# An attention and expert kernel: transposing the probability tiles on VectorE in 32x32 blocks and placing the blocks by DMA, in the place of TensorE transposes and PSUM copies

## The chip, the cores and the metric

The kernel runs on one core of a Trainium2 chip. The metric is the device time of one execution in microseconds (us), the median of the runs shown. TensorE (PE in the profile), VectorE (DVE), ScalarE (ACT) and GpSimd (POOL) each run their own instructions in order and wait for each other on semaphores; SyncE (SP) issues the DMAs.

## The reference: what is computed

One transformer layer in float32 on 8 batches of 512 tokens with 128 channels. The attention has 16 heads and three branches; the cost lies in the two causal ones, which share their queries and use different keys and values:

```python
def _attn(q, k, v, causal):
    scale = 1.0 / math.sqrt(q.shape[-1])
    s = jnp.einsum('bhqd,bhkd->bhqk', q, k) * scale
    if causal:
        Tq, Tk = (s.shape[-2], s.shape[-1])
        mask = jnp.tril(jnp.ones((Tq, Tk), dtype=bool))
        s = jnp.where(mask, s, jnp.finfo(s.dtype).min)
    return jnp.einsum('bhqk,bhkd->bhqd', jax.nn.softmax(s, axis=-1), v)
...
a1 = _attn(q, k1, v1, causal=True)
a2 = _attn(q, ks, vs, causal=False)
a3 = _attn(q, kw, vw, causal=True)
out = g[:, 0] * a1 + g[:, 1] * a2 + g[:, 2] * a3
out = out.transpose(0, 2, 1, 3).reshape(B, T, N_HEAD * V_HEAD)
return out @ w_proj
```

The branch a2 looks at 32 selected tokens. After the attention come a layer norm, a router over 64 experts (its choice needs each expert's scores sorted over all tokens) and the experts' gated MLPs.

## The kernel before

The attention is a loop over the 8 batches (the middle six in a hardware loop), with four passes each, one for every group of four heads. The text calls them passes 0 to 3 of a batch (g in the code). A pass has 16 slots (u in the code): slot u treats query tile u // 4 (128 queries) and head u % 4, both causal branches at once (a = 0, 1). A slot of query tile qt has qt + 1 key tiles of 128 for each branch, so the tiles that it works on are 128 x 256, 512, 768 or 1024 elements.

The work on one slot's tile goes through the engines in this order, and every engine's list is written out by hand:

- TensorE: `scores` writes the two branches' scores to PSUM (bank pairs alternate by slot, so it can be one or two slots ahead).
- VectorE: `row_max` (L1425). ScalarE: `exponentials` (L630), which also gives the sum. VectorE: `one_over` (L1434) at the start of the next slot. GpSimd: `normalise` (L424), in place in the tile `prob`.
- TensorE: `turn` (L936), two slots later: one 128x128 transpose for each key tile and branch, to PSUM banks 4 and 5. VectorE: `turned_out` (L1444) copies the result to `pTe` or `pTo` (even or odd query tile).
- TensorE: `weigh_values` (L953), once for a query tile when its four heads are turned: 8 (qt + 1) matmuls into bank 6. After the last query tile ScalarE copies the sum out (`att_out`, attT), TensorE projects it (`project`, L963) and VectorE adds it to the residual (`add_share`, L1452).

VectorE's slot is written as one_over(u-1), row_max(u), turned_out(u-2), then whatever else stands in this slot. Around this, the slots of a pass hold the preparation of the next pass (queries, keys and values of the next four heads: `q_in`, `k_in`, `tq_in`, `tk_in`, `v3_in`, `v1_in`, the rotary embedding on VectorE and GpSimd, and the selected branch), and parts of other batches: in pass 0 the layer norm and router of the batch before, from pass 1 on the 45 steps of the sort of its scores (`presort`, L1800 and L1801, spread by the table `presorts`), in pass 2 the layer norm of the next batch, in pass 3 the search for its 32 selected tokens. SP has little to do in these loops: three DMAs for a batch.

## Time and profile before

| | |
|---|---|
| median of 3 runs | 2495.28 us (2491.68 to 2496.5) |
| profiled execution, first to last instruction | 2490.8 us |
| attention passes, about | 82 to 1917 us of it |
| sort, choice and experts behind them | 1917 to 2491 us |
| TensorE busy | 2184.3 us |
| VectorE busy | 1938.4 us |
| ScalarE busy | 1108.8 us |
| GpSimd busy | 903.2 us |
| TensorE's transposes of prob, L936 | 361.3 us busy |
| VectorE's copies of them, L1444 | 418.2 us busy |

The span of 2490.8 us is from the first to the last instruction of one execution; the runs' median lies 4.5 us above it. Busy time of TensorE overlaps from one matmul to the next, so sums over groups are above what the engine's time line holds, and idle time matters only where the end of the run hangs on it.

### The profile page before, as it was taken

To read this page: it belongs to the slowest core of one execution; us is meant where nothing else is said; L and a number is where in the kernel's file an instruction comes from. 1 tells how busy PE (TensorE), PEld (TensorE's weight loads), DVE (VectorE), ACT (ScalarE), POOL (GpSimd) and SP (SyncE) were. 2 spreads that over 40 slices of the span, in tenths; PEclk is the share of its full clock that TensorE was granted. 3 is DMA by queue.
4 is the path that set the end of the run, shared out by engine and by line. 5 is a ranking of instruction groups with operands and counts; after the bars stand their busy time and mean duration, and the time that the engine had idled before them with its cause. 6 is when DMAs were issued, how large, how long until landed. Compare 5 with 4: busy or idle time off the path is not lost.

```text
span 2490.8 us, 47441 instructions
## 1 busy us (share of the span) xinstructions
PE 2184.3 (88%) x16176; PEld 1470.7 (59%) x16176; DVE 1938.4 (78%) x4182; ACT 1108.8 (45%) x3106; POOL 903.2 (36%) x753
## 2 busy tenths in 40 slices
PE   4899999999999999999999999999997003999999
PEld 3566666666666666666666666666664002666665
DVE  4578779978987898789879978988887997555554
ACT  2455555555555555555455545555553000222222
POOL 1354444444544454444444444545453000000000
PEclk9899999999999999999999999999998555999999
DMA  3000000000000000000000000000001200000000
GB/s 103 1 2 1 2 8 2 1 4 8 2 1 4 8 2 3 6 4 1 4 8 1 1 4 8 2 1 4 8 2 38 90 0 4 11 8 12 10 9 9
DMA packets 17821, 24.50 MB, mean 10 GB/s; under 512 B 4336, under 2 KB 11248, under 8 KB 17328
## 3 DMA queue, kind: packets, MB, share of 16 engines
q1 hardware_dynamic: 17584, 21.48, 3.1%
q8 instruction: 131, 2.15, 0.4%
q14 instruction: 106, 0.87, 0.1%
HBM read 13.87 MB, written 6.03 MB: 8 GB/s over the span
## 4 chain that ended last, share of the span: by engine, by line
PE 58%; DVE 27%; issue 10%; POOL 2%; ACT 2%; DVEq 0%; DMA 0%; SPq 0%; POOLq 0%; ACTq 0%
PE banks L920 14%; PE banks L936 8%; PE banks L953 5%; PE banks L1248 4%; PE banks L1225 4%; PE banks L1227 4%; PE banks L838 3%; DVE nmax L1425 3%; DVE pTe L1444 3%; PE banks L842 2%; DVE pTo L1444 2%; POOL prob L424 2%; PE banks L849 2%; DVE qT L1800 2%; DVE qT L1801 1%
## 5 line engine op out<-in xcount | busy, mean ns | idle before, releaser
L424 POOL TENSOR_TENSOR prob<-prob,rec 128x768 f32<-128x768 f32 (+3 forms) x480 | 621.5, 1295 | 550.7 <-DVE rec L1434 550.6
L630 ACT ACTIVATE prob<-banks,nmax 128x384 f32<-128x384 f32 (+3 forms) x960 | 507.2, 535 | 429.0 <-DVE nmax L1425 427.3
L1425 DVE TENSOR_REDUCE nmax<-banks 128x2 f32<-128x768 f32 (+3 forms) x512 | 417.3, 815 | 99.3 <-PE banks L922 97.8
L936 PEld LDWEIGHTS banks<-cst,prob 128*128 128x128 f32 x2496 | 286.9, 143 | 186.0 <-issue 109.5
L936 PE MATMUL banks<-cst,prob 128*128 128x128 f32 x2496 | 361.3, 277 | 37.5 <-DVE pTe L1444 16.9
L920 PE MATMUL banks<-k3T,qT 128*128 128x128 f32 (+3 forms) x1024 | 390.1, 463 | 0.0
L920 PE MATMUL banks<-k1T,qT 128*128 128x128 f32 (+3 forms) x1024 | 372.8, 446 | 16.3 <-issue 16.1
L1444 DVE COPY pTo<-banks 128x512 f32<-128x512 f32 (+1 forms) x256 | 243.4, 951 | 73.4 <-PE banks L936 71.9
L430 POOL TENSOR_TENSOR qk<-ra,rb 128x512 f32<-128x512 f32 x128 | 173.7, 1357 | 277.6 <-DVE rb L1310 277.6
L922 PE MATMUL banks<-maskb,identb 128*128 128x128 bf16 x1024 | 225.1, 220 | 0.0
L769 ACT ACTIVATE pTe<-banks,bup 128x512 f32<-128x512 f32 x128 | 88.0, 687 | 298.9 <-PE banks L1225 298.9
L1752 DVE SCALAR_TENSOR_TENSOR pTe<-banks,bgt,pTe 128x512 f32<-128x512 f32 x128 | 95.9, 749 | 145.2 <-PE banks L1227 145.2
L920 PEld LDWEIGHTS banks<-k3T,qT 128*128 128x128 f32 x1024 | 155.6, 192 | 87.9 <-issue 71.5
L1444 DVE COPY pTe<-banks 128x256 f32<-128x256 f32 (+1 forms) x256 | 174.8, 683 | 35.5 <-PE banks L936 34.9
L920 PEld LDWEIGHTS banks<-k1T,qT 128*128 128x128 f32 x1024 | 161.1, 191 | 56.4 <-issue 30.7
L630 ACT ACTIVATION_READ_ACCUMULATOR prob<-banks,nmax 128x1 f32 x960 | 191.4, 199 | 0.0
L922 PEld LDWEIGHTS banks<-maskb,identb 128*128 128x128 bf16 x1024 | 101.1, 99 | 101.7 <-issue 61.1
L1248 PEld LDWEIGHTS banks<-wide,pTe 128*128 128x128 f32 x1024 | 134.0, 192 | 43.5 <-issue 39.4
L838 PE MATMUL banks<-wide,nqT 96*128 96x512 f32 x256 | 148.2, 663 | 0.9 <-ACT k1n L548 0.8
L1248 PE MATMUL banks<-wide,pTe 128*128 128x128 f32 x1024 | 135.1, 275 | 0.5 <-DVE pTe L1760 0.5
L1225 PE MATMUL banks<-pTo,wide 128*128 (+1 forms) x256 | 133.1, 602 | 0.0
L1207 PE MATMUL banks<-cnt,cst 128*128 128x15 f32 (+1 forms) x26 | 7.9, 382 | 142.2 <-DVE cnt L1659 131.8
(256 smaller groups left out, 3566.9 us busy)
## 6 DMA issues: line engine op xcount, KB each, us to landing
x2dram<-attT SPq DMA_DIRECT2D x8, 256.0 KB, 2.0
pTo<-x2dram SPq DMA_DIRECT2D x1, 2048.0 KB, 9.6
prob<-prob SPq DMA_DIRECT2D x48, 32.0 KB, 1.8
wide<-in_w_up SPq DMA_DIRECT2D x1, 1024.0 KB, 11.6
wide<-in_w_gt SPq DMA_DIRECT2D x1, 1024.0 KB, 13.5
out_x<-xn SPq DMA_DIRECT2D x4, 256.0 KB, 2.3
out_x<-sq SPq DMA_DIRECT2D x4, 256.0 KB, 2.3
score_dram<-probT SPq DMA_DIRECT2D x7, 128.0 KB, 2.3
```

The source lines that it names most:

```text
L424: pool.tensor_tensor(p, p, rec[:, u % 2].unsqueeze(2).to_broadcast([P, 2, span(u)]), ALU.mult)\
L430: pool.tensor_tensor(qk[:, t % 2, :, KVL:KVL + ROPE], ra[:], rb[:], ALU.add).then_inc(rope_sum.sem, 1)
L630: ins = act.activation(probs(u)[:, a], score_tiles(u)[:, a], ACT.Exp, bias=nmax[:, u % 2, a:a + 1], accum_out=den[:, u % 2, a:a + 1])
L838: pe.matmul(side_b, nqT[:, tile(t)], wq[:, gn * HPG * HD:(gn + 1) * HPG * HD], start=True, stop=True)\
L920: pe.matmul(out_[:, a], qT[:, par, h, tile(qt)], keys[:, 0:W], start=True, stop=False, skip_group_check=True)
L922: mm = pe.matmul(out_[:, a, tile(qt)], identb[:], maskb[:], start=False, stop=True, skip_group_check=True)
L936: mm = pe.transpose(turn_tiles(u)[:, a, tile(kb)], probs(u)[:, a, tile(kb)], ident)
L953: mm = pe.matmul(bank(6)[h * VD:(h + 1) * VD, tile(qt)], v13[:, g % 2, a, kb, h], turned_tile(qt)[:, h, a, tile(kb)], start=False, stop=(a ...
L1225: pe.matmul(bank(s), wup[:, m * P:(m + 1) * P], x2nT[:, cols], start=True, stop=True)\
L1248: mm = pe.matmul(bank(6)[:, t * C:(t + 1) * C], hT[:, n % 2, t * P:(t + 1) * P], wdn[:, m * C:(m + 1) * C], start=False, stop=(m == HT - 1 ...
L1425: dve.tensor_reduce(nmax[:, u % 2], score_tiles(u), AX.X, ALU.max, negate=True).then_inc(maxed.sem, 1)
L1444: dve.tensor_copy(turned_tile(qt)[:, h, :, 0:span(u)], turn_tiles(u))\
```

## The change

`turn` and `turned_out` are gone. VectorE's new `flip` transposes every 32x32 block of a slot's tile by itself, from `prob` in SBUF to a new buffer `flipE` or `flipO` in SBUF. When the four heads of a query tile are flipped, SP's new `move` copies the blocks to where they belong across the partitions: 16 DMAs for a query tile, one for each pair of 32-partition quarters, each of 32 partitions and 1, 2, 3 or 4 KB in a partition. `weigh_values` waits for the last of them.

Since this takes longer, `weigh_values` of a query tile stands four slots later than before: query tiles 0 and 1 in slots 10 and 14, and 2 and 3 in slots 2 and 6 of the next pass. `att_out` moves from slot 3 to slot 7, `weigh_selected` and `project` from slots 5 and 4 to slot 8, `add_share` from slot 5 to slot 9. The layer norm of the finished batch moves from slots 5 to 10 to slots 10 to 15 of pass 0, its router from pass 0 to slots 3 to 7 of pass 1, and the sort follows by a new table. Bank 5 takes the small products that stood in bank 3 and partly in bank 7, bank 4 the projection. The values `v13` get four buffers. The scratch space for DMAs issued by GpSimd is made smaller; the kernel has none of these.

```diff
-        v13 = sb("v13", [P, 2, 2, TT, HPG, VD])
+        v13 = sb("v13", [P, NG, 2, TT, HPG, VD])
...
-        pTe = sb("pTe", [P, HPG, 2, (TT - 1) * P])
-        pTo = sb("pTo", [P, HPG, 2, TT * P])
+        pTe = sb("pTe", [P, P // SQ, HPG * 2 * (TT - 1), SQ])
+        pTo = sb("pTo", [P, P // SQ, HPG * 2 * TT, SQ])
+        flipE = sb("flipE", [P, P // SQ, HPG * 2 * (TT - 1), SQ])
+        flipO = sb("flipO", [P, P // SQ, HPG * 2 * TT, SQ])
...
+            def move(it, qt):
+
+                sp.wait_ge(flipped.sem, flipped.at(it, (qt + 1) * HPG))
+                for i in range(P // SQ):
+                    for j in range(P // SQ):
+                        sp.dma_start(turned_tile(qt)[j * SQ:(j + 1) * SQ, i], flipped_tile(qt)[i * SQ:(i + 1) * SQ, j])\
+                            .then_inc(moved[qt].sem, 16)
...
-            def turn(it, u, start=False):
-                pe.wait_ge(normed.sem, normed.at(it, u + 1))
...
-                for a in range(2):
-                    for kb in range(u // HPG + 1):
-                        mm = pe.transpose(turn_tiles(u)[:, a, tile(kb)], probs(u)[:, a, tile(kb)], ident)
-                mm.then_inc(turned.sem, 1)
...
             def weigh_values(it, g, qt):
-                pe.wait_ge(pT_ready.sem, pT_ready.at(it, (qt + 1) * HPG))
+                pe.wait_ge(moved[qt].sem, moved[qt].at(it, moved[qt].per))
...
                     scores(it, b, g, u, start)
+                    if u == 8 and not start:
+                        pe.wait_ge(att_ready.sem, att_ready.at(it - 1, 1))
+                        weigh_selected(it)
+                        project(it - 1, (g - 1) % NG)
...
-                    if u >= 2:
-                        turn(it, u - 2, start)
-                    elif not start:
-                        turn(it - 1, NU + u - 2)
                     if u % HPG == 2:
-                        if u >= 6:
-                            weigh_values(it, g, (u - 6) // HPG)
+                        if u >= 10:
+                            weigh_values(it, g, (u - 10) // HPG)
                         elif not start:
-                            weigh_values(it - 1, g + 1, TT - 1)
-                    if u == 5:
-                        weigh_selected(it, start)
+                            weigh_values(it - 1, (g - 1) % NG, (u + 6) // HPG)
...
-            def turned_out(it, u, first=False):
+            def flip(it, u, first=False):
+
                 qt, h = divmod(u, HPG)
-                dve.wait_ge(turned.sem, turned.at(it, u + 1))
+                n = 2 * (qt + 1)
+                dve.wait_ge(normed.sem, normed.at(it, u + 1))
                 if h == 0:
                     if qt >= 2:
-                        dve.wait_ge(summed.sem, summed.at(it, qt - 1))
+                        dve.wait_ge(moved[qt - 2].sem, moved[qt - 2].at(it, moved[qt - 2].per))
                     elif not first:
-                        dve.wait_ge(summed.sem, summed.at(it - 1, qt + 3))
-                dve.tensor_copy(turned_tile(qt)[:, h, :, 0:span(u)], turn_tiles(u))\
-                    .then_inc(pT_ready.sem, 1)
+                        dve.wait_ge(moved[qt + 2].sem, moved[qt + 2].at(it - 1, moved[qt + 2].per))
+                if h == HPG - 1 and qt >= 2:
+                    dve.wait_ge(summed.sem, summed.at(it, qt - 1))
+                elif h == HPG - 1 and not first:
+                    dve.wait_ge(summed.sem, summed.at(it - 1, qt + 3))
+                dve.transpose(flipped_tile(qt)[:, :, h * n:(h + 1) * n],
+                              probs(u).rearrange("p a (k j r) -> p j (a k) r", j=P // SQ, r=SQ))\
+                    .then_inc(flipped.sem, 1)
...
             1: [0, 0, 0, 0, 0, 0, 0, 0, 0, 2, 2, 2, 2, 2, 2, 2],
```

On VectorE this is the start of pass 0 in the hardware loop, slots 0 and 1, before the change (ISA and REGISTER_ALU rows are bookkeeping):

```order
L1434 RECIPROCAL rec<-den 128x2
L1420 ISA
L1424 REGISTER_ALU
L1425 TENSOR_REDUCE nmax<-banks 128x2
L1444 COPY pTo<-banks 128x1024
L1434 RECIPROCAL rec<-den 128x2
L1420 REGISTER_ALU
L1425 TENSOR_REDUCE nmax<-banks 128x2
L1444 COPY pTo<-banks 128x1024
```

The same place after the change:

```order
L1434 RECIPROCAL rec<-den 128x2
L1420 ISA
L1424 REGISTER_ALU
L1425 TENSOR_REDUCE nmax<-banks 128x2
L1450 STREAM_TRANSPOSE flipO<-prob 128x4x256
L1434 RECIPROCAL rec<-den 128x2
L1420 REGISTER_ALU
L1425 TENSOR_REDUCE nmax<-banks 128x2
L1447 ISA
L1450 STREAM_TRANSPOSE flipO<-prob 128x4x256
```

Each copy from PSUM has become one transpose from SBUF of the same number of elements, in the same slot; nothing else moved here.

On TensorE this is slot 5 of pass 1 before the change, between its scores and those of slot 6 (L936 is `turn`, L945 `weigh_selected`, L849 and L854 the preparation of the next pass):

```order
L849 MATMUL banks<-cst,qk 128x128 x4
L936 MATMUL banks<-cst,probx 128x128 x2
L945 MATMUL banks<-p2T,vsd 128x512
L854 MATMUL banks<-cst,qk 128x128 x4
L915 REGISTER_ALU
```

After the change, slot 6 of the same pass, its preparation (L862 is `q_in`, L866 `k_in`) with the values of query tile 3 (L962) between them and the scores of slot 7 behind them:

```order
L862 MATMUL banks<-wide,nqT 128x512
L962 MATMUL banks<-pTo,v 32x128 x32
L866 MATMUL banks<-wide,xnT 128x384
L939 REGISTER_ALU
L944 MATMUL banks<-k1T,qT 128x256
```

The transposes are gone from every slot, and the wait for the moved tile now stands in slot 6, ahead of the scores of slot 7.

On SP, this is the loop's new content from the second query tile of pass 0 on:

```order
L371 DMA pTo<-flipO 32x512 x16
L368 REGISTER_ALU
L371 DMA pTe<-flipE 32x768 x16
L368 REGISTER_ALU
L371 DMA pTo<-flipO 32x1024 x16
L364 ISA
L364 DMA x2dram<-attT 128x512
L368 ISA
L371 DMA pTe<-flipE 32x256 x16
```

SP issues 64 DMAs for a pass, where it had none, and the spill of the finished batch stands between two moves.

## Rows read from the trace of the kernel before

**Rows 1.** The page, part 1: busy us, share of the span, instructions
```profile
PE 2184.3 (88%) x16176; PEld 1470.7 (59%) x16176; DVE 1938.4 (78%) x4182; ACT 1108.8 (45%) x3106; POOL 903.2 (36%) x753
```

**Rows 2.** Residual additions, VectorE time line: start us, us; once in a pass
```profile
150.02 0.68 DVE L1452 TENSOR_TENSOR xres<-xres,banks 128x512 f32<-128x512 f32 x1
...
319.66 0.68 DVE L1452 TENSOR_TENSOR xres<-xres,banks 128x512 f32 x1
...
1020.08 0.68 DVE L1452 TENSOR_TENSOR xres<-xres,banks 128x512 f32 x1
...
1254.66 0.68 DVE L1452 TENSOR_TENSOR xres<-xres,banks 128x512 f32 x1
```

**Rows 3.** Windows, passes' slots 0-8, 9-15: length, busy PE, PEld, DVE, ACT, POOL, clock
```profile
1000.10:1033.30 33.20, 32.08 (x255) 23.37 (x256) 22.88 (x54) 18.41 (x56) 13.92 (x13) 1.00 0.01 2
1033.30:1060.40 27.10, 25.59 (x215) 16.72 (x214) 22.10 (x43) 13.02 (x37) 13.31 (x9) 1.00 0.03 11
1060.40:1089.00 28.60, 27.68 (x230) 19.80 (x230) 25.42 (x69) 18.23 (x57) 13.64 (x13) 1.00 0.03 6
1089.00:1112.70 23.70, 23.18 (x199) 14.70 (x197) 20.90 (x43) 12.09 (x34) 13.39 (x9) 1.00 0.01 2
1112.70:1144.30 31.60, 31.16 (x254) 22.80 (x251) 30.01 (x83) 19.20 (x59) 14.41 (x13) 1.00 0.00 1
1144.30:1171.50 27.20, 25.37 (x205) 15.72 (x205) 24.31 (x56) 14.28 (x41) 15.06 (x12) 1.00 0.01 2
1171.50:1208.60 37.10, 34.54 (x262) 24.32 (x260) 33.38 (x86) 17.95 (x56) 13.58 (x13) 0.95 0.00 1
1208.60:1234.70 26.10, 22.20 (x192) 14.02 (x190) 21.33 (x39) 12.99 (x35) 14.18 (x10) 1.00 0.04 8
```

**Rows 4.** Waits: engine, tile, line, releaser, us, times, longest us
```profile
DVE nmax L1425 <- PE banks L922: 97.8, 136, 3.7
```

**Rows 5.** TensorE time line: eight transposes and what follows them
```profile
1058.36 1.04 PE L936 MATMUL banks<-cst,prob 128*128 128x128 f32 x8
1059.24 0.81 PE L842 MATMUL banks<-wide,xnT 128*128 128x384 f32 x2
```

**Rows 6.** Groups by form, VectorE: the copies that are removed
```profile
L1444 DVE COPY pTo<-banks 128x1024 f32<-128x1024 f32 x128 | 156.0, 1219 | 51.0 <-PE banks L936 50.4
...
L1444 DVE COPY pTe<-banks 128x768 f32<-128x768 f32 x128 | 121.4, 949 | 28.5 <-PE banks L936 28.0
...
L1444 DVE COPY pTo<-banks 128x512 f32<-128x512 f32 x128 | 87.4, 683 | 22.4 <-PE banks L936 21.6
...
L1444 DVE COPY pTe<-banks 128x256 f32<-128x256 f32 x128 | 53.4, 417 | 6.9 <-PE banks L936 6.9
```

**Rows 7.** One line's instructions (L1801, sort): duration ns min/median/max
```profile
L1801 DVE TENSOR_TENSOR parts<-parts x288: 271/284/1382, 369.0 to 1952.2; 128x128 f32<-128x128 f32 x144
```

**Rows 8.** SBUF to SBUF DMAs of 32 partitions (L397): issue ns, landing us
```profile
L397 SPq DMA_DIRECT2D prob<-prob x48: 507/536/630, 2102.0 to 2412.9; - x48
...
DMA to landing us min/median/max: 1.7/1.8/1.9
```

**Rows 9.** DMA issues: KB, us to landing
```profile
pTo<-x2dram SPq DMA_DIRECT2D x1, 2048.0 KB, 9.6
```

**Rows 10.** Windows: slot 1's row_max to slot 6's scores, pass 1
```profile
1061.90:1077.90 16.00, 15.41 (x155) 12.43 (x156) 13.20 (x38) 10.49 (x34) 6.49 (x8) 1.00 0.05 11
```

**Rows 11.** TensorE time line: values of query tiles 0 and 2, and a waiting transpose
```profile
1023.32 0.64 PE L953 MATMUL banks<-pTe,v 128*32 128x128 f32 x16
...
1052.08 1.52 PE L953 MATMUL banks<-pTe,v 128*32 128x128 f32 x48
...
1062.49 1.09 PE L936 MATMUL banks<-cst,prob 128*128 128x128 f32 x8 [0.92 <-POOL prob L424]
```

**Rows 12.** TensorE time line: the first instruction of a new loop round
```profile
1233.71 0.48 PE L920 MATMUL banks<-k1T,qT 128*128 128x128 f32 x2 [3.12 <-issue]
```

**Rows 13.** Windows, TensorE alone, behind it: length, busy, clock
```profile
1234.00:1239.00 5.00, 5.00 (x23) 0.66 0.03 7
```

More of the change, by code:

```diff
@@ L44 @@
 SORT = 32
+SQ = 32
 NBLK = B // 2
@@ L213, in probs @@
                 return probx[:]
-            return prob[:, u % 3 if u < 3 else (u - 4) % 3, :, 0:span(u)]
+            slot = u % 3 if u < 3 else (u - 4) % 3
+            return prob[:, slot].rearrange("p a c -> p (a c)")[:, 0:2 * span(u)].rearrange("p (a c) -> p a c", a=2)
         def score_tiles(u):
@@ L680, in group @@
                                 k1_out(b + 1)
-                    if g == 0 and not first and u == 13:
+                    if u == 7 and not (first and g == 0):
+                        att_out(it - 1, b - 1 if g == 1 and not first else None)
+                    if g == 1 and not first and u == 2:
                         x2T_out(b - 1)
+                    if g == 1 and not first and u == 5:
+                        router_exp(b - 1)
+                    if g == 1 and not first and u == 8:
+                        runs_out(b - 1)
                     if u == NU - 1 and g == NG - 1 and not last:
@@ L961, in project @@
                 pe.wait_ge(att_ready.sem, att_ready.at(it, 1))
+                if not (isinstance(it, int) and it == 0):
+                    pe.wait_ge(x_done.sem, x_done.at(it, 0))
                 for t in range(TT):
-                    mm = pe.matmul(side_c[:, tile(t)], attT[:, tile(t)], wproj[:, g * C:(g + 1) * C],
+                    mm = pe.matmul(share[:, tile(t)], attT[:, tile(t)], wproj[:, g * C:(g + 1) * C],
                                    start=True, stop=True)
@@ L970, in x2T_in @@
                 for t in range(TT):
-                    mm = pe.transpose(side[:, tile(t)], xn[:, t], ident)
+                    mm = pe.transpose(side_c[:, tile(t)], xn[:, t], ident)
                 mm.then_inc(pe_x2T.sem, 1)
@@ L976, in router_in @@
                 for t in range(TT):
-                    mm = pe.matmul(side[:, t * EXPERTS:(t + 1) * EXPERTS], attT[:, tile(t)], wr[:],
+                    mm = pe.matmul(side_c[:, t * EXPERTS:(t + 1) * EXPERTS], attT[:, tile(t)], wr[:],
                                    start=True, stop=True)
@@ L994, in group @@
                 opening = g == 2 and not last
-                closing = g == 0 and not first
+                closing = g == 1 and not first
                 for u in range(NU):
@@ L1095, in group @@
                             s2_in(S)
-                    if g == 1 and not first and u == 1:
-                        runs_in(b - 1)
                     if opening:
@@ L1507, in group @@
                     if u >= 2:
-                        turned_out(it, u - 2, start)
+                        flip(it, u - 2, start)
                     elif not start:
-                        turned_out(it - 1, NU + u - 2)
-                    if u == 5 and not start:
+                        flip(it - 1, NU + u - 2)
+                    if u == 9 and not start:
                         add_share(it - 1, b if g else b - 1)
@@ L1537, in group @@
                         step = chains["t"]
-                        if u == 5:
+                        if u == 10:
                             dve.wait_ge(x_done.sem, x_done.at(it - 1, 1))
-                        if 5 <= u < 11:
-                            norm(step, rows_of(b - 1), u - 5, x2_ready)
-                        if u == 14:
+                        if 10 <= u < 16:
+                            norm(step, rows_of(b - 1), u - 10, x2_ready)
+                    if g == 1 and not first:
+                        step = chains["t"]
+                        if u == 4:
                             router_logits(step, b - 1)
-                        if u == 15:
+                        if u == 6:
                             router_probs(step, b - 1)
```

135 lines of the change are left out of this document (62 added, 73 removed).

## The prediction, made before the changed kernel was run

> **What bounds the kernel now.** I read the page's busy times first: TensorE 2184.3 us and VectorE 1938.4 us of a span of 2490.8 us [rows 1]. Neither fills the span, so the question is where each is the one that is waited for. The additions to the residual come once in a pass and give the period: 1020.08 to 1254.66 us is one batch of the loop, 234.6 us, and 150.02 to 319.66 are the three passes that lead from pass 1 of the first batch to pass 0 of the second, 56.5 us each [rows 2]. Next I cut one batch into its eight half passes, slots 0 to 8 and 9 to 15 [rows 3]. TensorE is busy for 221.8 us of the 234.6 and VectorE for 200.3 us (the sums of their columns). In slots 0 to 8 of passes 0 and 1 TensorE is full (32.08 of 33.20 and 27.68 of 28.60 us) and VectorE is not (22.88, 25.42). In slots 0 to 8 of passes 2 and 3 VectorE is full too (30.01 of 31.60, 33.38 of 37.10). In slots 9 to 15 both are nearly full, and they wait for each other: over the run VectorE's row_max waits 97.8 us for the scores [rows 4] and its copies 108.8 us for the transposes (the four idle times of [rows 6]). So the kernel is bound by both engines in turns, and taking work from TensorE pays in full only in the first halves of passes 0 and 1.
>
> **What the change removes from TensorE.** A pass has 80 transposes (4 heads x 2 branches x (1+2+3+4) key tiles). Eight of them, shown as 1.04 us, are followed by the next matmul after 0.88 us [rows 5]: 0.11 us each, 8.8 us for a pass, 282 us for the 32 passes. That is an upper bound of the gain, if nothing else limited.
>
> **What it does to VectorE.** It removes 512 copies, 418.2 us by their four forms (156.0 + 121.4 + 87.4 + 53.4) [rows 6], and adds 512 block transposes of the same element counts. The trace has no such instruction. From below: nothing excludes that reading from SBUF is a little quicker than from PSUM, so I let it fall by a tenth, -42 us. From above: twice the time of a copy, if a block has to be filled before it can be drained. The nearest rows are the copies themselves, whose times follow the element count (417 ns for 256, 1219 for 1024), and I take them: no change on VectorE.
>
> One danger for that price: VectorE's sort steps, with two SBUF inputs, take 284 ns at the median but up to 1382 [rows 7]; such long ones stand in the time line beside a GpSimd instruction. The flips read SBUF as well; the copies from PSUM did not. If each flip lost what the sort's two-input instructions lose on the mean against the median, about 0.1 us, that would be 512 x 0.1 = 51 us on VectorE. The Trainium skill (SBUF — State Buffer, section Who interferes with whom) says that a VectorE instruction with two SBUF inputs contends with a GpSimd instruction that reads SBUF, and one with a single SBUF input outside the two-port modes does not. By that rule the 51 us are zero; the slow sort steps agree with its first half, and no run here shows the second. I leave it out of the likeliest case.
>
> **The sum over a batch.** For each half pass I take the engine that will bound it.
> - First halves, passes 0 and 1, TensorE-bound: minus 36 transposes x 0.11 = 4.0 us, minus query tile 0's values (0.57 us to the next matmul; 0.64 shown), which move to slot 10, plus query tile 2's (1.45; 1.52 shown), which come to slot 2 [rows 11]: -3.1 us. Pass 0 starts with about 0.8 us more of transposes at half clock: 33.2 to 29.3. Pass 1 loses the transposes' wait of 0.9 us for GpSimd [rows 11] and receives the router's 1.3 us: 28.6 to 25.9.
> - First halves, passes 2 and 3, VectorE-bound: its busy time minus add_share, which goes to slot 9 (0.6), plus one sort step in pass 2 (0.5), plus some 0.6 us of small gaps: 31.6 to 30.5, and 37.1 to 33.8.
> - Second halves, VectorE-bound. Pass 0: 22.1 busy, minus the router's 2.3, plus the four norm steps that came from the first half (4.2), plus add_share 0.6, plus 0.9 for ScalarE's exponentials, which then end last in slots with nothing else: 27.1 to 25.5. Pass 1: 20.9 + 7 sort steps x 0.45 + 0.6 + 0.6: 23.7 to 25.3, a loss, since the sort can begin only after slot 8. Pass 2: 24.3 + 3 steps (1.4) + 0.6 + 0.5: 27.2 to 26.8. Pass 3: 21.3 + 2 long steps (1.6) + 0.6 + 0.4 + 2.9 for the loop's end, where TensorE waits 3.12 us for nothing shown [rows 12]: 26.1 to 26.8.
>
> The sum of the eight is 223.9 us for 234.6, a gain of 10.7, or 64 us over the six loop batches. The first batch has no sort, norm of a finished batch or router, so TensorE binds more of it: I take 20 us (7 for each of passes 0 and 1, 4 and 2 for the others). The last batch prepares less and by its like gives 15.
>
> **What the moves add.** SP had only three DMAs for a batch; now it issues 64 a pass. The nearest rows are the SBUF to SBUF DMAs of 32 partitions: 536 ns to issue at the median, 1.8 us to landing [rows 8]. So 16 issues take 8.6 us (9.3 with 0.04 us between), and the last block lands 11.1 us after the last flip. SP's 64 x 0.58 = 37 us fit in a pass. The data of query tile 3 are 2 MB; 2048 KB landed in 9.6 us from issue [rows 9], so bytes and issues ask for about the same.
> The tightest place is query tile 3: its last flip ends in slot 1, and TensorE wants it in slot 6, ahead of the scores of slot 7, and behind those stand row_max and the whole chain; VectorE's flip of slot 6 waits for the same blocks. Before, 16.0 us passed from slot 1's row_max to slot 6's scores, with TensorE busy for 15.4 of them [rows 10]. Take off 16 transposes (1.8) and their wait (0.9), projection and weigh_selected (1.75, now slot 8), 0.4 for query tile 2's values in the place of 3's, and the router's 0.2: 10.9 us; scores and q_in of slot 6 add 1.9. The flip ends 1.5 us after row_max began, which leaves 11.3 us for a move of 11.1 (12.5 where row_max follows its scores at once; here it came 1.2 late). Query tile 2's move, from slot 13 to slot 2, has 11 to 12 us. So the moves just fit; I charge 0.3 us a pass, 9 us. In VectorE-bound passes there is more room.
> Against this stands a rule of the Trainium skill (SBUF — State Buffer, section Door 1: The DMA port swizzle): a DMA on 32 partitions reaches only 8 of the 16 SBUF ports and moved 189 GB/s at 1 MiB. By it 2 MiB take 11.1 us, an estimate, the move 12.9 with its landing, and 1.6 us a pass would be lost where TensorE binds or more often, 50 us at most. The row of 9.6 us used 128 partitions, so no run shows this.
> At the end of the attention the last move is exposed: 11 us, once.
>
> **Sum.** 64 + 20 + 15 - 9 - 11 = 79 us. From the profiled execution's 2490.8 us that is 2412; the median of the runs lies 4.5 us above its span, so 2416 us. The case's own range, with each half pass 0.7 us off, is 2385 to 2455.
>
> **The rivals.**
> - *More comes back.* If VectorE's 200.3 us a batch were followed by hardly any wait (212 a batch), the gain is 22 a batch in the place of 10.7: near 2350. For it: its waits in slots 9 to 15 are mostly for TensorE. Against: row_max, exponentials and one_over are a chain that stays. Chance 0.12.
> - *The moves come late (slower side).* TensorE stalls in slots 2 and 6. A gain of 79 us over 31 passes is gone at 2.6 us a pass above the 0.3, that is when query tile 3's move takes 14.2 us from the last flip. With 4 us a pass it is 2416 - 9 + 124 = 2531. For it: sixteen DMAs in a row, each of up to 128 KB, have no like here, and the issue row's largest value is 630 ns. Against: with 630 ns for each it would be 12.5 us. Chance 0.21, of which 0.13 slower, 0.02 the same, 0.06 still faster.
> - *The flips are dear.* At twice a copy VectorE gets 378 us more (32 passes x 11.8 from start to start), less what first halves of passes 0 and 1 hide (16 x 5.4): about 2700. With mild contention of 51 us: 2460. Chance 0.11, of which 0.07 slower.
> - *TensorE's clock.* After the 3.12 us without work its granted clock was 0.66 over 5 us, between its levels of 1.2 and 2.4 GHz [rows 12, 13], and now it has idle time in every second half. One such dip in each half, 2 us where TensorE binds, costs 8 x 8 x 2 x 0.5 = 64 us: 2480. Against: gaps stay under 2 us in most slots, and window rows with TensorE at 93% show a clock of 1.00 [rows 3]. Chance 0.06, of which 0.02 slower.
> That the change doesn't take the transposes away is excluded by the order of the instructions.
>
> **How the numbers follow.** The forecast has 0.50. A measurement of this kernel can tell about 0.2% from no change. Faster: 0.50 + 0.12 + 0.06 + 0.04 (mild flips) + 0.03 (a mild clock) = 0.75; the same 0.02 + 0.01 = 0.03; slower 0.13 + 0.07 + 0.02 = 0.22. The range from 2365 to 2530 leaves out the dear flips, the worst of the late moves and the far end of the first rival.
>
> **What would show it.** After: 512 transposes of 417 to 1220 ns by form; VectorE's busy time in the loop unchanged; no wait of row_max or flip for TensorE's transposes; moves' issues at 0.54 us, landing 11 us after the flip; TensorE's wait for `moved` under 1 us a pass; a batch of 224 us; granted clock near 1.00. The prediction is wrong if the waits for moves pass 2.6 us a pass, if the flips of 1024 elements are longer than 1.3 us, or if the time between half passes does not follow the fuller engine.

## The result: slower by 1.2%

The changed kernel takes 2523.56 us (median of 4 runs, 2522.51 to 2525.98) where the kernel before took 2494.84 beside it: a ratio of 1.0121, with a 95% interval from 1.0106 to 1.0135. The forecast was 2416 us. The profiled execution has a span of 2521.9 us, against 2490.8.

The page of the changed kernel: busy us, share and instructions of each engine.

```profile
PE 1994.6 (79%) x13616; PEld 1239.9 (49%) x13616; DVE 1942.9 (77%) x4182; ACT 1098.1 (44%) x3106; POOL 900.3 (36%) x753
```

Against [rows 1] TensorE loses 190 us of busy time (its transposes had 361), VectorE gains 4.5. So the work went as planned and the time went the other way. The price of the flips, by form (busy us, mean ns | idle before, releaser):

```profile
L1450 DVE STREAM_TRANSPOSE flipO<-prob 128x1024 f32<-128x1024 f32 x128 | 157.8, 1233 | 1.0 <-POOL prob L448 1.0
L1450 DVE STREAM_TRANSPOSE flipE<-prob 128x768 f32<-128x768 f32 x128 | 123.7, 966 | 0.0
L1450 DVE STREAM_TRANSPOSE flipO<-prob 128x512 f32<-128x512 f32 x128 | 89.7, 701 | 3.3 <-DMA pTo<-flipO 2.7 <-POOL prob L448 0.6
L1450 DVE STREAM_TRANSPOSE flipE<-prob 128x256 f32<-128x256 f32 x96 | 41.6, 433 | 1.9 <-DMA pTe<-flipE 1.8
```

Each is some 16 ns longer than the copy of the same size [rows 6], and they hardly wait. Next the waits of the whole run (us in total, times, longest):

```profile
DVE nmax L1425 <- PE banks L946: 126.6, 101, 4.1
DVE rec L1434 <- ACT prob L654: 71.0, 84, 2.6
PE banks L926 <- POOL p L477: 69.7, 25, 4.4
DVE vsd L1396 <- ACT kstok L625: 47.3, 32, 3.0
PE banks L904 <- POOL kstok L458: 40.4, 25, 2.7
```

The copies' waits for transposes are gone (108.8 us), but the wait of row_max for the scores is longer than before, 126.6 us for 97.8 [rows 4], and there are four waits that were small before. Two are TensorE's, for pieces of the selected branch: at t2_in (L926, the transposes of its probabilities) for GpSimd's normalise_selected, 4.4 us in all before, and at ksT_in (L904, the transposes of its keys), 2.7 us before. In the kernel before TensorE still had transposes of prob to do at these places. Two are VectorE's: the reciprocal (`one_over`, 25.9 us before) and vsd_out (L1396, the gated values of the selected tokens, 3.0 us before) wait for ScalarE.

The half passes of one batch, cut from row_max to row_max, show where it went (length, busy PE, PEld, DVE, ACT, POOL, clock, DMA), the like of [rows 3]:

```profile
1009.78:1039.95 30.17, 29.27 (x242) 19.78 (x242) 17.82 (x41) 17.88 (x56) 11.83 (x14) 0.96 0.42 96
1039.95:1065.50 25.55, 17.19 (x116) 8.28 (x114) 24.83 (x49) 11.58 (x34) 13.00 (x9) 1.00 0.38 92
1065.50:1097.03 31.53, 30.11 (x253) 21.29 (x254) 19.74 (x49) 19.83 (x62) 13.38 (x13) 0.95 0.43 102
1097.03:1122.65 25.62, 18.92 (x116) 9.63 (x117) 25.01 (x57) 11.94 (x34) 13.43 (x9) 0.91 0.40 97
1122.65:1155.65 33.00, 29.92 (x247) 20.46 (x246) 31.40 (x85) 18.55 (x58) 14.36 (x13) 0.96 0.38 90
1155.65:1182.72 27.07, 20.52 (x132) 10.44 (x132) 25.98 (x64) 14.53 (x41) 15.34 (x12) 1.00 0.33 80
1182.72:1218.42 35.70, 31.00 (x260) 21.34 (x260) 32.26 (x86) 18.21 (x57) 13.59 (x13) 1.00 0.38 89
1218.42:1245.88 27.46, 16.62 (x112) 8.52 (x110) 23.84 (x45) 12.16 (x34) 15.38 (x10) 0.91 0.39 95
```

Over the six loop batches the means are 30.2, 25.5, 31.2, 25.6, 33.1, 27.1, 37.3 and 27.5 us, 237.5 a batch; before they were 233.3 a batch, a little under the one that the prediction read (234.6). The second halves came out as forecast (25.5, 25.3, 26.8, 26.8). The first halves did not: forecast 29.3, 25.9, 30.5, 33.8. And the granted clock, 1.00 in seven of the eight windows of [rows 3], now is at its lower level, 1.2 GHz, for a part of many of them: 154 us of the six batches' 1425, by the clock's record in the trace, where it was 34 of 1400.

### The profile page after: what moved, and what is told of

Same layout as the page of the kernel before. It is cut to its first block, busy times and chain, and to the rows that moved or that the text cites. A ratio compares the mean times of both kernels' runs of the same rounds, so it can differ in the third digit from the quotient of the medians.

```text
span 2521.9 us, 44130 instructions
## 1 busy us (share of the span) xinstructions
PE 1994.6 (79%) x13616; PEld 1239.9 (49%) x13616; DVE 1942.9 (77%) x4182; ACT 1098.1 (44%) x3106; POOL 900.3 (36%) x753
## 4 chain that ended last, share of the span: by engine, by line
PE 39%; DVE 29%; issue 16%; SPq 5%; ACT 4%; POOL 4%; DMA 1%; DVEq 1%; POOLq 0%; ACTq 0%
PE banks L944 8%; SPq L371 5%; PE banks L1248 4%; PE banks L1225 4%; PE banks L1227 4%; DVE flipO L1450 4%; DVE flipE L1450 3%; DVE nmax L1425 3%; PE banks L962 3%; ACT prob L654 2%; PE banks L862 2%; POOL prob L448 2%; PE banks L866 2%; DVE qT L1809 2%; DVE qT L1810 1%
## 5 line engine op out<-in xcount | busy, mean ns | idle before, releaser
L1425 DVE TENSOR_REDUCE nmax<-banks 128x2 f32<-128x768 f32 (+3 forms) x512 | 416.6, 814 | 132.7 <-PE banks L946 126.6
L944 PE MATMUL banks<-k1T,qT 128*128 128x128 f32 (+3 forms) x1024 | 396.1, 470 | 74.1 <-ACT prob L654 48.8
L944 PE MATMUL banks<-k3T,qT 128*128 128x128 f32 (+3 forms) x1024 | 402.9, 477 | 0.0
L944 PEld LDWEIGHTS banks<-k1T,qT 128*128 128x128 f32 x1024 | 172.0, 200 | 180.7 <-ACT prob L654 75.5
L1450 DVE STREAM_TRANSPOSE flipO<-prob 128x512 f32<-128x512 f32 (+1 forms) x256 | 247.5, 967 | 4.3 <-DMA pTo<-flipO 2.7
L944 PEld LDWEIGHTS banks<-k3T,qT 128*128 128x128 f32 x1024 | 163.9, 202 | 92.4 <-issue 75.5
L862 PE MATMUL banks<-wide,nqT 96*128 96x512 f32 x256 | 166.0, 735 | 1.2 <-ACT k1n L572 0.8
L1450 DVE STREAM_TRANSPOSE flipE<-prob 128x768 f32<-128x768 f32 (+1 forms) x224 | 165.2, 738 | 1.9 <-DMA pTe<-flipE 1.8
L1434 DVE RECIPROCAL rec<-den 128x2 f32<-128x2 f32 x512 | 81.2, 159 | 94.2 <-ACT prob L654 71.0
L866 PE MATMUL banks<-wide,xnT 128*128 128x384 f32 x256 | 121.4, 558 | 19.4 <-ACT p2T L644 13.3
L1225 PE MATMUL banks<-pTo,wide 128*128 (+1 forms) x256 | 133.1, 602 | 0.0
L1227 PE MATMUL banks<-pTo,wide 128*128 (+1 forms) x256 | 132.5, 599 | 0.0
## 6 DMA issues: line engine op xcount, KB each, us to landing
wide<-in_w_up SPq DMA_DIRECT2D x1, 1024.0 KB, 11.6
```

The costliest lines, as they stand in the source:

```text
L862: pe.matmul(side_b, nqT[:, tile(t)], wq[:, gn * HPG * HD:(gn + 1) * HPG * HD], start=True, stop=True)\
L866: pe.matmul(side[:, 0:HPG * KD], xnT[:, tile(t)], wink[:, gn * HPG * KD:(gn + 1) * HPG * KD], start=True, stop=True).then_inc(pe_k.sem, 1)
L944: pe.matmul(out_[:, a], qT[:, par, h, tile(qt)], keys[:, 0:W], start=True, stop=False, skip_group_check=True)
L1225: pe.matmul(bank(s), wup[:, m * P:(m + 1) * P], x2nT[:, cols], start=True, stop=True)\
L1227: pe.matmul(bank(2 + s), wgt[:, m * P:(m + 1) * P], x2nT[:, cols], start=True, stop=True)\
L1425: dve.tensor_reduce(nmax[:, u % 2], score_tiles(u), AX.X, ALU.max, negate=True).then_inc(maxed.sem, 1)
```

## The experiments

All times are medians of 4 runs or more. Each ratio is to the kernel before on the same chip (2493.2 to 2496.3 us); the rows were taken on several chips, and where two intervals overlap, the difference of the two times is uncertain. "Half-clock" is the time at 1.2 GHz within the six loop batches of the profiled execution. The edits are given in short form.

| kernel | us | ratio to before, 95% | half-clock, us |
|---|---|---|---|
| before | 2494.8 | | 34 |
| the change | 2523.6 | 1.0121 (1.0106 to 1.0135) | 154 |
| e2_idle_turns | 2579.4 | 1.0340 (1.0322 to 1.0358) | 82 |
| e3_one_dma | 2517.4 | 1.0086 (1.0067 to 1.0105) | 192 |
| e13_fill_wait | 2511.0 | 1.0071 (1.0046 to 1.0096) | 116 |
| e1_sel_first | 2497.3 | 1.0010 (0.9996 to 1.0023) | 170 |
| e4_sel_turns | 2552.5 | 1.0229 (1.0211 to 1.0247) | 96 |
| e6_half_turns | 2515.2 | 1.0072 (1.0051 to 1.0094) | 123 |
| e5_t2_later | 2489.2 | 0.9975 (0.9963 to 0.9988) | 164 |
| e8_t2_runs | 2486.3 | 0.9957 (0.9936 to 0.9979) | 157 |
| e7_all | 2519.7 | 1.0087 (1.0064 to 1.0110) | 143 |
| e9b_split | 2475.8 | 0.9919 (0.9893 to 0.9945) | 164 |
| e12_late (no moves) | 2474.0 | 0.9922 (0.9898 to 0.9946) | 154 |
| e10b_direct (no moves) | 2444.4 | 0.9813 (0.9772 to 0.9853) | 99 |

**Slot 8 (e1_sel_first).** The time lines of TensorE, ScalarE and VectorE in slot 8 of pass 1 of the changed kernel (start, us, what, idle before):

```profile
1090.83 1.08 PE L954 MATMUL banks<-p2T,vsd 128*128 128x512 f32 x2
1091.74 1.05 PE L974 MATMUL banks<-wide,attT 128*128 128x128 f32 x8
1092.72 0.83 PE L896 MATMUL banks<-wide,selT 128*32 128x384 f32 x2
...
1094.01 0.48 ACT L624 ACTIVATE ksraw<-banks 32x384 f32<-32x384 f32 x1 [2.99 <-PE banks L898]
...
1094.56 0.75 ACT L677 ACTIVATE probT<-banks 64x256 f32<-64x256 f32 x2
1094.68 0.35 DVE L1396 SCALAR_TENSOR_TENSOR vsd<-banks,gate,cst 128x128 f32<-128x128 f32 x1 [2.08 <-ACT kstok L625]
...
1096.86 0.17 DVE L1434 RECIPROCAL rec<-den 128x2 f32<-128x2 f32 x1 [1.83 <-ACT prob L654]
```

weigh_selected and project (L954, L974), new in this slot, run 1.9 us ahead of sel_in (L896, the matmuls that make the keys and values of the selected tokens). ScalarE stands 2.99 us before the copy of sel_in's result and only then does the slot's exponentials; VectorE stands 2.08 us at vsd_out and 1.83 at the reciprocal. From row_max to row_max this slot takes 6.0 us; before it took 2.7. Work that does not lengthen TensorE's sum in this half pass lengthened a chain over three engines. The edit of e1_sel_first:

```
-   scores; weigh_selected; project; sel_in          # slot 8, TensorE
+   scores; sel_in; weigh_selected; project
-   vsd = sb("vsd", [P, HPG * VD])
+   vsd = sb("vsd", [P, 2, HPG * VD])                # weigh_selected reads vsd[:, g % 2]
```

> The changed kernel, but in slot 8 TensorE does sel_in before weigh_selected and project (vsd has two buffers for it). Theory A (order of slot 8): in the changed kernel about 2 us of weigh_selected and project stand ahead of sel_in, ScalarE waits with the copy of it ahead of its exponentials, VectorE with vsd_out ahead of its next reciprocal; slot 8 takes 5.3, 6.0, 3.7, 4.8 us in the four passes where before it took 3.1, 2.7, 3.3, 2.5. With sel_in first it falls by about 1.5 to 2 us in passes 0, 1 and 3 and less in pass 2: 35 to 55 us in all, 2470 to 2490 us. Theory B (the clock alone): the time stays within 8 us of 2523 us. Theory C (late moves alone): the same, or slower, because the moves have less time.

It gave 26 us less than the change, below the 35 to 55 expected but far outside what the rivals allowed. The clock did not give it: the half-clock time is 170 us, where the change has 154. Slot 8 of the four passes fell from 5.3, 6.0, 3.7 and 4.8 us to 4.6, 4.5, 3.1 and 3.9, which is 22 us over six batches, and VectorE's wait at vsd_out to 10.9 us:

```profile
DVE vsd L1396 <- ACT kstok L625: 10.9, 19, 3.0
```

**TensorE's work (e2_idle_turns, e4_sel_turns).** The 80 transposes a pass come back, of the identity:

```
+   if u >= 2 and u not in (8, 9, 10): idle_turns(8 if u == 7 else 2 * ((u - 2) // HPG + 1))
+   elif u < 2 and not start: idle_turns(2 * TT)
+   if u == 10: pe.wait_ge(x_done.sem, x_done.at(it - 1, 1)); idle_turns(10)
    # idle_turns(n): n times pe.transpose(bank(4)[:, tile], ident, ident)
```

> The changed kernel, but TensorE again does 80 transposes a pass, of the identity into a PSUM bank that nobody reads, at nearly the places where the removed ones stood; nobody waits for them. Theory B (the clock): TensorE's half-clock stretches, 184 us between 200 and 1916 us in the changed kernel and 38 in the kernel before, go back to under 70 us; they cost half of their length in the first halves of the passes, so 25 to 40 us come back, against which stand 3 to 4 us of work in each TensorE-bound first half of passes 0 and 1 (16 of them, 50 us at most): 2500 to 2545 us, that is, 282 us of added work cost next to nothing. Theory D (TensorE's work is what counts, as the prediction had it): plus 60 us or more, 2580 us or more. Theory A alone: the first halves of passes 0 and 1 grow by 3 to 4 us, the others not: about 2575 us.

> Both edits together: sel_in first in slot 8, and the 80 transposes of the identity. Theories A and B together: the time of sel_in first (2470 to 2490 us) less 10 to 30 us for the clock, plus the work in TensorE-bound halves: 2465 to 2500 us. If the work of TensorE is what counts, 2530 us or more.

They cost 56 us on the change and 55 on e1_sel_first. Theory B's 2500 to 2545 was wrong. The 2579 us lie between theory A alone (about 2575) and theory D (2580 or more), so e2 doesn't tell these two apart; e4's 2552 is what was expected if TensorE's work is what counts (2530 or more). The clock did recover (half-clock 154 to 82 us), and yet the time rose. So taking the transposes out is worth some 55 us, clock included, as far as transposes that nobody waits for stand for the old ones; and e2, which has about TensorE's old work, is 85 us above the kernel before. Read so, the change is a gain of 56 us on top of a loss of 85: what had to be found is the 85. In the first half of pass 1, at a clock of 1.00 in both, 36 transposes made 2.6 us (32.46 against 29.85 below), not the 4.0 that the prediction took off for them:

```profile
1094.39:1126.85 32.46, 31.16 (x281) 23.44 (x282) 20.01 (x49) 19.82 (x62) 13.36 (x13) 1.00 0.42 102
```

**The moves' length (e3_one_dma).**

```
-   for i in range(4):
-       for j in range(4):
-           sp.dma_start(turned_tile(qt)[j * SQ:(j + 1) * SQ, i], flipped_tile(qt)[i * SQ:(i + 1) * SQ, j])
+   sp.dma_start(turned_tile(qt), flipped_tile(qt))
```

> The changed kernel, but each move is one DMA that copies the flipped tile to the turned one partition by partition, in the place of sixteen that set the blocks across: the bytes are the same, the placing is left out, so the output is not the reference's. Theory C (late moves): query tile 3's move takes 12.75 us from its last flip to its last landing; as one DMA it takes 8 to 10 us, TensorE no longer waits for it (28 us in the changed kernel, 8.2 of them at the end), and the time falls by 20 to 40 us, to about 2490 us. Theories A and B: the waits for the moves go, and 8 to 15 us with them, 5 of them at the end of the attention: 2508 to 2516 us.

Only 6 us came back, near what the other theories said (2508 to 2516). It may understate the waits: TensorE waited 14 us less for moves, but the half-clock time was 38 us longer. What waited for the moves in the changed kernel, and their issue:

```profile
L371 SPq DMA_DIRECT2D pTo<-flipO x1024: 507/591/2320, 107.8 to 1936.6; - x171
...
  PE banks L962: 28.3, 14
```

TensorE waited 28.3 us in 32 passes, 16.5 of them at the end of the attention (below): lateness of the moves as such is small.

**The wait at t2_in, and runs_out (e5_t2_later, e8_t2_runs).** TensorE's time line at the end of pass 0, and at the end of pass 3, where the loop turns round:

```profile
1061.88 0.63 PE L926 MATMUL banks<-cst,p 128*128 128x128 f32 x4 [2.97 <-POOL p L477]
...
1065.80 0.91 PE L866 MATMUL banks<-wide,xnT 128*128 128x384 f32 x2 [1.77 <-ACT p2T L644]
...
1239.61 0.63 PE L926 MATMUL banks<-cst,p 128*128 128x128 f32 x4 [2.54 <-POOL p L477]
...
1244.22 0.79 PE L944 MATMUL banks<-k1T,qT 128*128 128x128 f32 x2 [3.98 <-issue]
```

Behind t2_in stand the next pass's scores and q_in; TensorE enters the half pass that it bounds with 4.7 us lost. The second edit concerns runs_out, ScalarE's copy of the router's output.

```
-   if u == 15: t2_in(S)                  # e5: into bank 7, k_in waits for its copy
+   if u == 3 and not start: t2_in(it)    # into bank 4, in the next pass
-   if g == 1 and u == 8: runs_out; exponentials     # e8: ScalarE
+   exponentials; if g == 1 and u == 8: runs_out
```

> As e1_sel_first, and t2_in, for which TensorE waits 3.0 us at the end of three of four passes (and k_in 1.5 us behind it for the copy), goes to slot 3 of the next pass, into bank 4. Theory E (in-order waits of TensorE at the end of a pass): the stalls at t2_in and k_in go, TensorE enters the TensorE-bound first halves of passes 0 and 1 earlier, and 1 to 2 us a pass come back in passes 0, 1 and 3: 2497 falls to 2455 to 2475 us; fewer falls of the clock as well. Rival: those stalls lie where VectorE is the bound and only their clock mattered; TensorE then waits as long at the scores for ScalarE: 2487 to 2497 us.

> As e5_t2_later, and in pass 1 ScalarE copies the router's output (runs_out, 1.1 us) behind the exponentials of slot 8 in the place of ahead of them. In that slot VectorE's reciprocal waits 1.8 us for the exponentials: 1 to 1.8 us come back in seven passes, 7 to 12 us below e5_t2_later. If TensorE bounds that half pass anyway, nothing.

The first gave 8 us, in the rival's range (2487 to 2497). The waits of 3 us at t2_in went, but TensorE then stands as long at the scores, for the exponentials (2.75 us in pass 0 slot 15, 1.77 in slot 13), since VectorE bounds these halves. The slots show where e5 gained: the last slot of pass 3 fell from 5.6 to 3.6 us, 12 us in six rounds. There TensorE had stood 2.5 us for t2_in and then 4.0 at the turn of the loop; in e5 it stands 2.1 to 2.3 us in all. Pass 0's first half fell by 0.6 us, those of passes 1 to 3 grew by 0.7 to 0.8. The second edit shows no effect clear of noise: 3 us with overlapping intervals, and slot 8 of pass 1, for which it was meant, takes 4.6 us in both. e8_t2_runs is 0.4% faster than the kernel before.

**The clock (e6_half_turns, e7_all, e13_fill_wait).** Where the clock costs, the change's own trace shows best, since the same half pass with the same instructions ran at different clocks in different batches. Three pairs of windows, pass 1 slots 0 to 8, pass 1 slots 9 to 15, pass 3 slots 0 to 8 (one window of each pair stands above):

```profile
587.16:617.01 29.85, 28.42 (x253) 20.37 (x254) 19.98 (x48) 19.72 (x62) 13.40 (x13) 1.00 0.45 108
...
858.24:883.86 25.62, 17.65 (x117) 8.56 (x117) 25.01 (x58) 12.00 (x35) 13.43 (x9) 1.00 0.40 97
...
702.71:741.66 38.95, 35.34 (x260) 24.60 (x260) 32.34 (x85) 18.21 (x57) 13.58 (x13) 0.87 0.35 82
```

In the TensorE-bound half a clock of 0.95 in the place of 1.00 costs 1.7 us (31.53 against 29.85). In the VectorE-bound half 0.91 costs nothing (25.62 both). In pass 3, where both are full, 0.87 costs 3.25 us (38.95 against 35.70). The Trainium skill (TensorE: Matmul & The Clock Gate, section HAM oscillation — how this bites in real kernels) reckons the penalty as half of the time at the lower level; the first pair agrees (3.4 us at half clock, 1.7 lost), the second shows that off the bound it is nothing. The mean clock of a window doesn't fix the price: in e8_t2_runs the first half of pass 3 takes 36.42 us in five batches and 38.03 in the sixth, all at 0.91. The edits:

```
e6:  if u >= 11: idle_turns(2 * ((u - 2) // HPG + 1));  if u == 10: idle_turns(10)    # on e1, 44 a pass
e7:  the same on e8_t2_runs
e13: if u == 15 and g != 2: idle_turns(24); t2_in(S)                                  # on the change
```

> As e1_sel_first, and in slots 10 to 15 alone TensorE does 44 transposes a pass (those that stood there before the change, but of the identity into a bank that nobody reads). Theory B (the clock): TensorE idles 5 to 7 us in these halves, so the 44 transposes (4.8 us) fit and cost nothing; the half-clock stretches fall from 198 us to under 110 us, and the first halves give back half of what they lose there, 1 to 1.5 us in each of four: 2470 to 2487 us. Rival (work counts wherever it stands): 44/80 of the 55 to 57 us that all 80 cost, 2525 us.

> As e8_t2_runs, with the 44 transposes of e6_half_turns. If clock and order add up: 2440 to 2465 us, the fastest of all. If the later t2_in has already ended the falls of the clock, the transposes bring nothing or cost up to 10 us against e8_t2_runs.

> The changed kernel (2523 us) with 24 transposes of the identity (2.6 us) just ahead of t2_in in passes 0, 1 and 3, where TensorE waits 3.0, 3.0 and 2.5 us anyway, so that they cost no time. Theory B (the clock): the falls behind this wait (pass 1 slots 14, 15 and 0, pass 3 slot 15) go, half-clock time in the loop falls from 184 us by 40 to 80 us, and half of what stood in first halves comes back: 8 to 20 us, 2503 to 2515 us. Rival (the falls have other causes, or cost nothing): 2519 us or more.

e6 and e7 missed: 18 us slower than e1_sel_first and 33 slower than e8_t2_runs. In e6 the clock gained (half-clock 170 to 123 us), and the first halves of passes 0 and 1 are 8 us shorter in six batches. But the half passes that got the transposes, which I had held for free, grew: those of passes 0 and 1 from 25.5 and 25.6 to 26.2 us and that of pass 3 from 26.9 to 27.9, 14 us in six batches, although TensorE was busy for only 17 to 19 us of those of passes 0 and 1 in the change. Another 12 us are in the first batch and 6 in pass 3's first halves. In e7 the clock gained little (157 to 143 us), and 11 us of the loop's 28 are in the first half of pass 0, which got no transposes. Why these halves and the first batch grew stays open. That transposes put between scores delay the scores fits the second halves; no run shows it apart. In e13 the 24 transposes stand only in a wait that is there anyway, and there they pay: 12.5 us less than the change, with 576 transposes more (37 us more busy TensorE). Pass 1 slots 0 to 8, batch 4, is at 1.00 and as short as the change's undisturbed one:

```profile
1055.26:1085.11 29.85, 28.43 (x253) 20.38 (x254) 19.99 (x49) 19.72 (x62) 13.40 (x13) 1.00 0.45 108
```

**Slot 6 (e9b_split).**

```
-   if u == 6: weigh_values(it - 1, .., 3)
+   if u == 6: weigh_values(it - 1, .., 3, (0,))      # 32 matmuls
+   if u == 7: weigh_values(it - 1, .., 3, (1,))      # 32 matmuls; att_out behind slot 7's exponentials
```

> As e8_t2_runs, but the values of query tile 3, 64 matmuls that all stand in slot 6 since the change, are halved between slots 6 and 7, and ScalarE's att_out goes behind the exponentials of slot 7. Theory G (slot 6 is overfull): TensorE's slot 6 takes 4.8 to 5.8 us of matmuls against 2.2 in slots 5 and 7, and VectorE waits for the scores of slot 7 1.6, 2.1 and 3.3 us in passes 1, 0 and 3; half of the values are 0.9 us: 0.5 to 0.9 us a pass come back, 2463 to 2475 us against 2486. Rival: TensorE bounds these halves as a whole, and the order inside does nothing: 2480 to 2488 us.

2475.8 us, 10 under e8_t2_runs by the medians and 6 by the profiled executions, with intervals that overlap, and just above what was expected. The overfull slot is not where it came from in passes 0 and 1: slot 6 fell from 4.3 us to 3.4 and 3.5, but slot 7 grew from 2.9 to 3.5 and 3.7. Windows at about the same clock, pass 1 and pass 3, slots 0 to 8, of e8_t2_runs and then of e9b_split:

```profile
1276.60:1306.46 29.86, 29.31 (x252) 20.82 (x252) 20.04 (x49) 19.61 (x61) 14.56 (x14) 0.94 0.45 108
1392.52:1428.94 36.42, 32.55 (x257) 22.37 (x256) 32.22 (x85) 17.81 (x57) 13.57 (x13) 0.91 0.36 84
```

```profile
1269.92:1299.48 29.56, 29.21 (x252) 20.83 (x253) 20.03 (x48) 19.74 (x61) 14.56 (x14) 0.94 0.46 109
1615.88:1651.43 35.55, 32.13 (x256) 22.10 (x254) 32.23 (x86) 17.68 (x56) 13.56 (x13) 0.90 0.37 86
```

The gain is 0.3 us in pass 1 and 0.9 in pass 3. The edit also moved att_out behind the exponentials, and no run tells the two apart. e9b_split computes all that the reference does and is under both kernels, 0.8% under the one before.

**The delay (e12_late, e10b_direct).** In both TensorE reads the flipped blocks as they are and nothing is moved.

```
-   pe.wait_ge(moved[qt].sem, ..)                     # both
+   pe.wait_ge(flipped.sem, flipped.at(it, (qt + 1) * HPG))
e12: values in slots 10, 14, 2, 6, project in slot 8  (as in the change; a buffer for each tile)
e10: values in slots 6, 10, 14, 2, project and weigh_selected in slot 5,
     att_out in slot 4 behind the exponentials (in e12 in slot 7, ahead of them)
```

> As e8_t2_runs (2486 us), without the moves: TensorE reads the tile of flipped blocks as it is (the placing of the blocks is left out), from a buffer of its own for each query tile, but at the later slots 10, 14, 2 and 6, with the projection in slot 8. It splits the 42 us between e8_t2_runs and e10b_direct. If what costs is the delay (values and projection four slots later, the end included), the time stays above 2470 us; if it is the waits for the moves and their transfers beside the other work, it falls to 2450 us or less. From the trace of e8_t2_runs, in which TensorE waits 35 us for moves in all, 8 of them at the end, I expect 2455 to 2465 us.

> As e8_t2_runs, but without the moves: TensorE reads the tile of flipped blocks as it is (so the sums of the values are wrong; the matmuls have the same shapes and count), at the slots of the kernel before (6, 10, 14 and 2), and the projection stands in slot 5. Nothing is issued by SyncE for it. Theory F (the delay by the moves, values and projection four slots later, and their waits are what is left of the loss): 30 us or more come back, 2440 to 2455 us. Rival (the moves cost what TensorE waits for them, some 1 us a pass, and the rest is the clock and the in-order waits): 10 to 20 us, of them 12 at the end of the attention: 2466 to 2476 us.

Against e8_t2_runs (2486.3) the moves themselves, their waits and transfers, are 12 us (e12), less than the 21 to 31 I had expected, and above the 2470 us that e12's expectation set as the mark of the delay. The slots that they force, with att_out's new place, are another 30 (e10), as theory F said. The 12 us are at the end of the attention: from the last row_max to the end of the run it is 601.6 us in e8_t2_runs and 589.2 in e12_late, while the six loop batches take 1391.9 and 1393.4. (The profiled executions differ by 19 us, 6 of them in the first batch.) The 30 are mostly in the loop, 1393.4 to 1370.5 us, 3 at the end, and a part of them comes by way of the clock, whose half-clock time is 154 us in e12 and 99 in e10. TensorE's time line at the end, of the change and then of e10b_direct:

```profile
1928.62 2.79 PE L962 MATMUL banks<-pTe,v 128*32 128x128 f32 x48 [8.78 <-DMA pTe<-flipE]
1939.11 3.64 PE L962 MATMUL banks<-pTo,v 128*32 128x128 f32 x64 [7.70 <-DMA pTo<-flipO]
```

```profile
1862.00 3.62 PE L959 MATMUL banks<-flipO,v 128*32 128x128 f32 x64 [6.43 <-DVE flipO L1445]
```

In the change, query tile 2's move is still on its way when the passes end, and 3's follows; in e10 only the last flip is waited for. From the last row_max on it is 601.9 us in the change, 586.9 before and 586.3 in e10b_direct.

## Why the prediction was wrong

**Where the 110 us are.** 2411.8 us was the sum for the profiled execution, 2521.9 came. The half-pass table is 13.6 us a batch too low (237.5 against 223.9), 82 us in six; another 8 since the batch that I read was 1.3 us above the mean. The first batch gained 9 us in the place of 20, the last lost 2 in the place of gaining 15, the end lost 15 in the place of 11 (11, 17 and 4 us), and the attention's first row_max came 2 us earlier. The 9 us charged for late moves are to be taken off, for they are in the table's measured times. One sum of the table is off by itself: the terms given for pass 3's first half (33.38 busy, -0.6 and +0.6) add up to 33.4 us, not 33.8.

**The step that failed** is "For each half pass I take the engine that will bound it": it sums busy times and takes the order inside a half pass, and the slot in which a piece lands, as free. VectorE's second halves obeyed it within 0.7 us. In the first halves it missed by 0.9, 5.3, 2.6 and 3.5 us. I wrote "projection and weigh_selected (1.75, now slot 8)" and only subtracted them where they left; what stood behind them in slot 8 I did not ask. e1_sel_first puts that at 26 us, the largest cause shown. e5 adds 8 us for the in-order wait at t2_in, gained at the turn of the loop, and e9b_split some 6 to 10 for the values of query tile 3 and att_out.

One term was mis-sized as well: the 36 transposes of a TensorE-bound first half were taken off at 4.0 us, and put back they cost 2.6 (e2, at a clock of 1.00), which makes 1.4 us of the 5.3 missed in pass 1.

**The moves** were sized well and costed badly. I had 11.1 us from the last flip to the last landing for query tile 3; it is 12.75 at the median, under the 14.2 of break-even. TensorE's waits within the passes are 12 us in all (28.3 less the 16.5 at the end), 0.4 us a pass where I charged 0.3. What I did not charge is that the values stand four slots later and the projection in slot 8: 30 us by e10 against e12, att_out's place and some of the clock included. At the end the moves cost 12 us (e12 against e8), close to the 11 of the prediction. The rival of the late moves named the wrong price for this.

**The clock** was a rival at 0.06 and 64 us, and came. The argument against it, "gaps stay under 2 us in most slots", was read from the kernel before, in which TensorE still had the transposes to fill them; in the trace after, falls follow waits of 2.5 to 3.1 us (t2_in, ksT_in, and imp_in of the next batch's search in pass 2), but also several shorter ones. The kernel before had such a case, too: the 0.95 of pass 3's first half [rows 3] is a fall in slot 5 of every loop batch, and in the 10 us ahead of it TensorE was never idle for more than 0.8 us. From the undisturbed windows it costs about 1.3 us in the first halves of passes 0 and 1 each, 1.6 in pass 3's first and 1.4 in its second (27.5 against 26.1 in e13's clean batches), some 5.6 us a batch, 34 in six; e13 gave 12.5 back. This is an estimate, read from pairs, not from a kernel in which the clock alone was restored, and it is against a full clock, which the kernel before didn't have either (34 us at half clock).

**Do the parts close?** 2523.6 less 26 (slot 8), 8 and 3 (t2_in, runs_out), 12 (moves) and 30 (delay) is 2444, e10b_direct. That is no test, since each number is the difference of two kernels in this row. Slot 6's 6 to 10 us lie within the delay, since e10 does those values in slot 2. A test is e2: its 56 us for the transposes, added to e10b_direct, give 2500 us, 5 above the kernel before. So the order of the pieces, the moves and the delay make up most of the 85 us, if the parts add up so.

The forecast is 28 us below e10b_direct, and it had charged 20 us for moves that e10b_direct doesn't make, so like for like 48 are missing. Of the 50 us of the profiled executions, 14 are in the last batch (a gain of 1 in the place of 15), 5 in the first, 8 are the batch read above the mean, 27 are in the loop, and start and end gave 3 back. In the loop the first halves of passes 1, 2 and 3 take 27.9, 32.7 and 36.0 us on the mean, 2.0 to 2.2 above the forecast, the other five together 1.9 below it. The clock isn't the main cause, for in pass 1 it was full in all six batches, and pass 3's took 35.41 us at a full clock, too:

```profile
1024.14:1052.09 27.95, 27.30 (x223) 19.36 (x224) 19.83 (x49) 18.67 (x59) 13.36 (x13) 1.00 0.03 11
1138.37:1173.78 35.41, 30.15 (x231) 20.36 (x232) 32.35 (x85) 18.43 (x57) 13.56 (x13) 1.00 0.01 1
```

In pass 1, 1.4 of the 2.0 us are the price of the transposes; the rest stays open.

**What was right:** the flips at the price of the copies (rows above; the ends of -42 and +378 us fell away), VectorE's busy time unchanged, and that taking the transposes away is a gain by itself, some 55 us net of the clock. With 0.75 for faster I held this one part for the whole effect.

## What to carry to other kernels

Taking work off an engine that shares the bound pays only to the extent that the order around it was not built on that work: here it hid in-order waits and kept the clock up. Filler work pays only in a wait that is there anyway: 24 transposes there gave 12.5 us back, 44 in slots with other work cost 18. When a change moves pieces between slots, write down for each slot which engine stands first in each queue and what is behind it, and count the chain over the engines (here sel_in, ScalarE's copy, vsd_out, the reciprocal), besides the sums. A transfer that fits its window still costs the slots by which its consumer moves, and behind the last round its own length is exposed (12 us here).

## What the runs showed of the hardware

- A flip on VectorE costs as much as a copy out of PSUM of the same size plus 14 to 18 ns: 433, 701, 966 and 1233 ns for 256, 512, 768 and 1024 elements per partition.
- A move of sixteen DMAs takes about the same whatever its bytes: from the end of the last flip to the last landing 12.3, 11.4, 11.6 and 12.75 us at the median for query tiles 0 to 3, whose DMAs have 32, 64, 96 and 128 KB each. From the start of the first issue to the end of the last it is 10.7 us for tile 0 and 10.8 for tile 3. So it is the issue that limits here, 0.63 to 0.68 us each in a row, while one landing takes 1.8 to 2.4 us. One DMA of 2048 KB on 128 partitions landed in 8.6 us and one of 512 KB in 3.2 (e3). The 12.9 us that the prediction worked out from the port rule of the Trainium skill (SBUF — State Buffer, section Door 1: The DMA port swizzle) were right in number only: by its 189 GB/s tile 0's 512 KB would take 2.8 us, an estimate, where tile 3's take 11.1, and the two moves differ by 0.5 us.
- TensorE's clock also falls where no single wait is long. In e7_all five falls stand in slot 2 of pass 2 with no idle time of TensorE over 0.3 us in the 10 us ahead; I have no rule for them. Within a window the mean clock doesn't give the loss either (36.42 and 38.03 us, both at 0.91, in e8_t2_runs).
